# A two-layer transformer kernel: a scan's C-row loads, B parts and softplus are reordered, and the second softplus is kept partly in PSUM

## The chip, the cores and the metric

The kernel runs on one core of a Trainium2 chip. The time is the device time of one execution in microseconds (us), from the first to the last instruction and what lies around them. The engines are named as in the profile: PE is TensorE, DVE is VectorE, ACT is ScalarE, POOL is GpSimd, SP is SyncE, which issues the transfers.

## The reference

Two layers work on x, float32, of shape 2 x 1024 x 128, each with a mixer and a feed-forward part behind a layer norm, each added to x. The change touches the third of these four parts, a selective scan over the 1024 positions, with 32 states for each of 128 channels:

```python
dt = jax.nn.softplus(jnp.einsum('bsd,ed->bse', x, dt_w) + dt_b)
A = -jnp.exp(log_A)
b = jnp.einsum('bsd,nd->bsn', x, B_w) + B_b
c = jnp.einsum('bsd,nd->bsn', x, C_w) + C_b

def step(h, inp):
    x_t, dt_t, b_t, c_t = inp
    A_bar = jnp.exp(A[None] * dt_t[..., None])
    h = A_bar * h + (dt_t * x_t)[..., None] * b_t[:, None, :]
    y = jnp.einsum('bdn,bn->bd', h, c_t) + D_skip * x_t
    return (h, y)
```

The first part is attention with 16 heads, the second a gated feed-forward layer with inputs rounded to a four-bit grid, the fourth a mixture of 8 experts of which 2 are chosen for each token.

## The kernel before

The whole program is one launch. Each engine has its own list of instructions, written out by hand, and waits on semaphores for what the other engines have done; an engine does its list in order, so whatever stands behind a waiting instruction waits too.

The scan is done channel by partition: a tile is 128 channels by 1024 positions. Batch and state together give 64 rounds, m = 0 to 63, called states below; m = 0 to 31 belong to batch 0. Each state goes through the engines like this:

- ACT makes the factor `abar` as an exponential of dt times a column of A (`factors`, L984).
- PE puts B's row, repeated over the partitions, into two of PSUM's eight banks (`fill`). In one form it multiplies a selector with three bfloat16 parts of B (L1754), and DVE then multiplies the result by dt*x (`inflow`, L1300). In the other form ("turned") ACT scales eight turned tiles of dt*x with B's columns (`scaled`, L1010, into one of two buffers `dtb`) and PE turns them into PSUM (L1749). States 0, 1, 2, 6, 10, 12, 15, 18 and 21 have the first form among the early ones.
- DVE does the recurrence along the positions as one instruction (`scan`, L1312).
- POOL multiplies the result by C's row (`outflow`, L811, into `hc`), which SP has loaded from DRAM, repeated over the partitions, into `cbr` (`load_c`, L714).
- PE adds `hc` up over the states in two further banks (`total`, L1795), always five states behind `fill`.

`abar`, `hst`, `hc` and `cbr` have four buffers each, used in turn. So factor m waits for scan m - 4, outflow m for `total` of m - 4, scan m for outflow m - 4, and the load of row m for outflow m - 4. `fill` of m waits for scan m - 2.

While batch 0's states run, batch 1 is made ready in between. Its dt is a softplus, max(z, 0) + ln(1 + exp(-|z|)), done in steps: `softplus_exp` on ACT (z, then Abs and Exp), `softplus_u` (1 + e, on DVE, L1266), `softplus_lost` (what 1 + e lost in rounding, DVE, L1276), `softplus_ln` (ACT, L972; it needs another function table than the exponentials around it), and `softplus_dt` (two DVE steps, L1281 and L1282). Then `inflow_factor` (DVE, L1287) makes dt*x. Its B is split into three bfloat16 parts by `first_parts` (ACT, L965), `b_rest` (DVE, L1271), `second_parts` (ACT, L977) and `b_lost` (DVE, L1292). Its C rows go to DRAM as one store (L718) once `bc_projected(3)` (DVE, L1259, behind scan 4) has made them. The places of these steps between the states are fixed by lines such as `if m == 14: second_parts(1)`.

In SP's list both stores stand ahead of all rows but the first four:

```python
for b in range(BATCH):
    sp.wait_ge(s_bc, 4 * (b + 1))
    ...
```

In the second half of the scan DVE also adds up batch 0's result (`add_scanned`, L1318), starts the last layer norm (L388 to L407), takes the rounding rest of the normed x (`lower_x`, L1352, which waits for ACT's L1056) and begins to choose the experts (`pick_two`, L1360 to L1371).

## Time and profile before

| What | Value |
|---|---|
| Time, median of 3 runs | 943.81 us (941.43 to 944.65) |
| The profiled execution | 943.99 us |
| Its span, first to last instruction | 942.2 us |
| Mean granted clock of TensorE | 0.934 of full speed |
| Busy: PE, DVE, ACT, POOL | 777.8, 788.3, 688.5, 239.9 us |
| The scan's first and last recurrence start at | 528.0 and 729.1 us |

The profile is of one execution. A busy time is the sum of an engine's instructions; register, branch, semaphore and transfer-issuing instructions are not counted. A row of a timeline may merge several like instructions that follow each other; its second number is then the time of all of them. Brackets at a row's end give how long the engine had been idle ahead of it and whose instruction ended that.

### The profile page before, as it was taken

The numbers are of one execution on the slowest core, as the hardware profiler recorded it, in microseconds if no ns is written. First come the engines' busy times: TensorE is split into PE (matmuls) and PEld (weight loads), VectorE is DVE, ScalarE is ACT, GpSimd is POOL, SyncE is SP. The second block draws the span as 40 slices with busy tenths as digits, with TensorE's granted clock in tenths as the row PEclk, the third lists the DMA queues.
The fourth block names the chain that finished last, engine by engine and source line by source line (L and its number), as shares of the span: only waits on it lengthen the run. The fifth ranks groups of instructions, "written<-read, shape, count | busy, mean of one in ns | idle before, by whom it ended". The sixth has DMA issues, their size and how long they took to land.

```text
span 942.2 us, 12528 instructions
## 1 busy us (share of the span) xinstructions
PE 777.8 (83%) x4257; PEld 411.2 (44%) x4272; DVE 788.3 (84%) x746; ACT 688.5 (73%) x1300; POOL 239.9 (25%) x133
## 2 busy tenths in 40 slices
PE   4689999999999999985565665766657877999998
PEld 2312222222112122223534454555657665888886
DVE  5997998899899998866949989999989764788864
ACT  2406888888788788783465796999996856888884
POOL 3800000000000000010100457897968401222100
PEclk9958999999999999997797788999998998999999
DMA  4313133221213110003002054454544303221111
GB/s 131 96 35 96 57 95 94 77 81 45 64 60 88 35 38 12 13 13 104 1 0 75 21 182 146 165 203 163 179 176 136 91 0 113 68 67 68 45 46 45
DMA packets 41687, 75.96 MB, mean 81 GB/s; under 512 B 7584, under 2 KB 25352, under 8 KB 40856
## 3 DMA queue, kind: packets, MB, share of 16 engines
q1 hardware_dynamic: 41624, 75.17, 25.0%
q8 instruction: 34, 0.56, 0.2%
q14 instruction: 29, 0.24, 0.1%
HBM read 64.99 MB, written 8.85 MB: 78 GB/s over the span
## 4 chain that ended last, share of the span: by engine, by line
PE 47%; DVE 24%; ACT 16%; issue 9%; DMA 2%; POOL 1%; DVEq 0%; ACTq 0%; POOLq 0%; SPq 0%
PE ps L1572 9%; PE ps L1597 9%; ACT dtb L1010 7%; DVE nmax_k L1180 7%; PE ps L1849 6%; PE ps L1850 6%; PE ps L1851 6%; PE ps L1543 4%; ACT abar L984 3%; DVE hst L1312 3%; DVE nmax L1177 3%; ACT prob L884 1%; PE ps L1650 1%; PE ps L1674 1%; PE ps L1749 1%
## 5 line engine op out<-in xcount | busy, mean ns | idle before, releaser
L884 ACT ACTIVATE prob<-ps 128x512 f32<-128x512 f32 x512 | 272.5, 598 | 92.0 <-PE ps L1572 90.0
L1180 DVE TENSOR_REDUCE nmax_k<-ps 128x2 f32<-128x1024 f32 x224 | 262.4, 1219 | 28.2 <-PE ps L1543 27.0
L811 POOL TENSOR_TENSOR hc<-hst,cbr 128x1024 f32<-128x1024 f32 x63 | 153.1, 2454 | 42.4 <-DVE hst L1312 23.6
L1572 PE MATMUL ps<-qs,ks 96*128 96x512 bf16 x512 | 160.1, 388 | 4.0 <-ACT prob L884 2.6
L1312 DVE TENSOR_TENSOR_SCAN hst<-abar,ps 128x1024 f32<-128x1024 f32 x64 | 143.1, 2274 | 6.7 <-PE ps L1749 4.2
L1597 PE MATMUL ps<-prob,vq 128*16 128x512 f32 x1024 | 134.9, 599 | 0.8 <-ACT prob L884 0.7
L1422 DVE TENSOR_TENSOR act_l<-act_t,act_h 128x1024 fp32r<-128x1024 f32 x64 | 86.4, 1362 | 39.2 <-ACT act_h L1108 39.2
L1010 ACT ACTIVATE dtb<-dtxt,bt 128x128 f32<-128x128 f32 x352 | 108.1, 411 | 0.9 <-PE ps L1749 0.9
L1104 ACT ACTIVATE act_t<-ps,b1t 128x512 f32<-128x512 f32 x128 | 81.9, 681 | 31.4 <-PE ps L1851 31.4
L1749 PE MATMUL ps<-ident,dtb 128*128 128x128 f32 x352 | 56.3, 303 | 57.4 <-DVE hst L1312 43.0
L1572 PEld LDWEIGHTS ps<-qs,ks 96*128 96x128 bf16 x512 | 34.1, 97 | 153.6 <-ACT prob L884 122.3
L984 ACT ACTIVATE abar<-dt,a_neg 128x1024 f32<-128x1024 f32 x64 | 72.5, 1158 | 2.7 <-DVE hst L1312 2.6
L1543 PE MATMUL ps<-km,qm 32*128 32x512 bf16 x448 | 67.5, 384 | 8.3 <-DVE nmax_k L1180 7.5
L1749 PEld LDWEIGHTS ps<-ident,dtb 128*128 128x128 f32 x352 | 42.8, 154 | 70.4 <-DVE hst L1312 51.9
L1795 PE MATMUL ps<-ident,hc 128*128 128x128 f32 x512 | 71.1, 286 | 0.7 <-DVE hc L1453 0.7
L1108 ACT ACTIVATE act_h<-act_t 128x1024 fp32r<-128x1024 f32 x64 | 67.9, 1061 | 2.0
L1795 PEld LDWEIGHTS ps<-ident,hc 128*128 128x128 f32 x512 | 63.6, 150 | 4.6 <-DVE hc L1453 0.9
L786 POOL COPY vq<-v 128x256 f32<-128x256 f32 x8 | 3.1, 399 | 243.9 <-PE ps L1597 243.9
L452 POOL TENSOR_SCALAR stat<-stat 128x8 f32<-128x8 f32 x8 | 2.8, 350 | 233.9 <-DVE stat L400 167.0
L1849 PE MATMUL ps<-act_h,w_l 128*128 128x512 f32 x128 | 52.0, 406 | 6.1 <-DVE act_l L1422 6.1
L1849 PE MATMUL ps<-xh,w_l 128*128 128x512 f32 x128 | 50.7, 396 | 3.2 <-ACT act_t L1104 2.2
L1850 PE MATMUL ps<-act_l,w_h 128*128 128x512 f32 x128 | 51.4, 402 | 0.0
(204 smaller groups left out, 1083.6 us busy)
## 6 DMA issues: line engine op xcount, KB each, us to landing
cbr<-s_dram SPq DMA_DIRECT2D x64, 512.0 KB, 4.0
gate<-c_dram SPq DMA_DIRECT2D x6, 1024.0 KB, 4.5
qs<-q_dram SPq DMA_DIRECT2D x16, 288.0 KB
ks<-k_dram SPq DMA_DIRECT2D x48, 96.0 KB
o_dram<-o_sb SPq DMA_DIRECT2D x16, 256.0 KB, 2.1
wf<-in_L_ffn_w SPq DMA_DIRECT2D x8, 256.0 KB, 5.2
wfq<-in_L_ffn_w SPq DMA_DIRECT2D x8, 256.0 KB, 5.2
gate<-c_dram SPq DMA_DIRECT2D x4, 512.0 KB, 4.2
```

Source lines behind the costliest of these rows:

```text
L811: nc.gpsimd.tensor_tensor(hc[:, m % RING], hst[:, m % RING], cbr[:, m % RING], ALU.mult).then_inc(s_hc, 1)
L884: nc.scalar.activation(prob[:, n % 8], ps[:, 4 + (first + n) % 3], ACT.Exp, scale=ATT_SCALE).then_inc(s_exp, 1)
L1010: ins = nc.scalar.activation(dtb[:, t % 2, k], dtxt[:, b, k], ACT.Copy, scale=bt[:, b, k, n:n + 1])
L1180: nc.vector.tensor_reduce(nmax_k[:, half, kk, 2 * pair:2 * pair + 2, qt], ps[:, 2 * pair:2 * pair + 2, :], AX.X, ALU.max, negate=True).the ...
L1312: nc.vector.tensor_tensor_scan(hst[:, m % RING], abar[:, m % RING], inflow_ps(m).rearrange("p k t -> p (k t)"), 0.0, ALU.mult, ALU.add).th ...
L1543: mm = nc.tensor.matmul(ps[:, 2 * pair + n], qm[p][rows, half, qt * P:(qt + 1) * P], km[p][rows, kk, :], start=True, stop=True)
L1572: nc.tensor.matmul(ps[:, 4 + (first + n) % 3], ks[p][:, kt // 4, j, kt % 4 * P:(kt % 4 + 1) * P], qs[p][:, half, j, :], start=True, stop=T ...
L1597: mm = nc.tensor.matmul(ps[32 * j:32 * j + VW, 7], vq[p][:, kt, j, :], prob[:, (4 * s + j) % 8], start=(kt == 0), stop=(kt == KT - 1))
L1749: mm = nc.tensor.transpose(ps[:, 2 * (m % 2) + k // 4, k % 4 * P:(k % 4 + 1) * P], dtb[:, t % 2, k], ident[:])
L1795: mm = nc.tensor.matmul(ps[:, 6 + k // 4, k % 4 * P:(k % 4 + 1) * P], hc[:, m % RING, k * P:(k + 1) * P], ident[:], start=False, stop=(n = ...
L1849: nc.tensor.matmul(dst, w_l, r_h, start=start, stop=False)
L1850: nc.tensor.matmul(dst, w_h, r_l, start=False, stop=False)
```

## The change

Six things are done.

- SP's list has the store of batch 1's C between the loads of row 15 and row 16, and the wait for it ahead of row 32.
- For batch 1, 1 + e and its logarithm are kept in banks 4 and 5 of PSUM (`grown`, `logs`) and no longer in `dtx` and `ln_u`; `softplus_u(1)` waits for `bc_projected(3)`, which read these banks.
- `softplus_lost(1)` stands right behind `softplus_u(1)`, ahead of state 5, and signals by a semaphore of its own, for which ACT waits ahead of `softplus_ln(1)`.
- `softplus_ln(1)` stands behind factor 7 and not behind factor 6; the first step of `softplus_dt` writes to `logs` and not to `dt`.
- On DVE `softplus_dt(1)` stands behind scan 9 (before: 8), `inflow_factor(1)` behind scan 11 (before: 10), `b_rest(1)` behind scan 12 (before: 13).
- On ACT `second_parts(1)` stands behind factor 17 (before: 14).

```diff
--- before.py
+++ after.py
@@ -286,6 +286,7 @@
         s_z = sem("s_z")
         s_e = sem("s_e")
         s_u = sem("s_u")
+        s_lost = sem("s_lost")
         s_ln = sem("s_ln")
         s_dt = sem("s_dt")
         s_bp = sem("s_bp")
@@ -360,6 +361,14 @@
 
             return parts[rows, u] if u < 6 else num_b[rows, PARTS * (u - 6) * BANK:PARTS * (u - 5) * BANK].rearrange("c (n t) -> c n t", t=BANK)
 
+        def grown(b):
+
+            return ps[:, 4:6].rearrange("p k t -> p (k t)") if b else dtx[:, 0:SEQ]
+
+        def logs(b):
+
+            return ps[:, 4:6].rearrange("p k t -> p (k t)") if b else ln_u[:]
+
         def inflow_ps(m):
 
             return ps[:, 2 * (m % 2):2 * (m % 2) + 2, :]
@@ -713,16 +722,18 @@
                 b, n = divmod(m, NSTATE)
                 sp.dma_start(cbr[:, m % RING], s_dram[b, n:n + 1].to_broadcast([P, SEQ])).then_inc(s_c[m % RING], 16)
 
-            for b in range(BATCH):
+            def store_c(b):
                 sp.wait_ge(s_bc, 4 * (b + 1))
                 sp.dma_start(s_dram[b], bc32[0:NSTATE, 1, b * SEQ:(b + 1) * SEQ]).then_inc(s_c_out[b], 16)
-                if b == 0:
-                    sp.wait_ge(s_c_out[0], 16)
-                    sp.wait_ge(s_quant, HID_PIECE[3] + 1)
-                    for m in range(RING):
-                        load_c(m)
-            sp.wait_ge(s_c_out[1], 16)
-            for m in range(RING, BATCH * NSTATE):
+
+            store_c(0)
+            sp.wait_ge(s_c_out[0], 16)
+            sp.wait_ge(s_quant, HID_PIECE[3] + 1)
+            for m in range(BATCH * NSTATE):
+                if m == NSTATE // 2:
+                    store_c(1)
+                if m == NSTATE:
+                    sp.wait_ge(s_c_out[1], 16)
                 load_c(m)
 
             def first_gates(b):
@@ -965,11 +976,10 @@
                 nc.scalar.activation(bcp[:, w], bc32[:, 0, w], ACT.Copy).then_inc(s_bp, 1)
 
             def softplus_ln(b):
-                w = slice(b * SEQ, (b + 1) * SEQ)
                 act.wait_ge(s_u, b + 1)
                 if b:
-                    act.wait_ge(s_dt, 2 * b)
-                nc.scalar.activation(ln_u[:], dtx[:, w], ACT.Ln).then_inc(s_ln, 1)
+                    act.wait_ge(s_lost, b + 1)
+                nc.scalar.activation(logs(b), grown(b), ACT.Ln).then_inc(s_ln, 1)
 
             def second_parts(b):
                 w = slice(b * SEQ, (b + 1) * SEQ)
@@ -1070,14 +1080,14 @@
                 if m == NSTATE:
                     act.wait_ge(s_dt, 3)
                 factors(m)
-                if m == 6:
+                if m == 7:
                     softplus_ln(1)
                 if m == 10:
                     first_parts(1)
-                if m == 14:
-                    second_parts(1)
                 if m == 16:
                     skipped(1)
+                if m == 17:
+                    second_parts(1)
                 if m == 20:
                     turned_dtx(1, 0)
                     turned_dtx(1, 1)
@@ -1263,7 +1273,9 @@
             def softplus_u(b):
                 w = slice(b * SEQ, (b + 1) * SEQ)
                 dve.wait_ge(s_e, 2 * b + 2)
-                nc.vector.tensor_scalar(dtx[:, w], dt[:, w], 1.0, None, ALU.add).then_inc(s_u, 1)
+                if b:
+                    dve.wait_ge(s_bc, 2 * CHUNKS)
+                nc.vector.tensor_scalar(grown(b), dt[:, w], 1.0, None, ALU.add).then_inc(s_u, 1)
 
             def b_rest(b):
                 w = slice(b * SEQ, (b + 1) * SEQ)
@@ -1273,13 +1285,14 @@
             def softplus_lost(b):
                 w = slice(b * SEQ, (b + 1) * SEQ)
                 dve.wait_ge(s_u, b + 1)
-                dve_step(nc.vector.scalar_tensor_tensor(dt[:, w], dtx[:, w], 1.0, dt[:, w], ALU.subtract, ALU.subtract))
+                nc.vector.scalar_tensor_tensor(dt[:, w], grown(b), 1.0, dt[:, w], ALU.subtract, ALU.subtract).then_inc(s_lost, 1)
+                dve.wait_ge(s_lost, b + 1)
 
             def softplus_dt(b):
                 w = slice(b * SEQ, (b + 1) * SEQ)
                 dve.wait_ge(s_ln, b + 1)
-                dve_step(nc.vector.tensor_tensor(dt[:, w], ln_u[:], dt[:, w], ALU.subtract))
-                nc.vector.scalar_tensor_tensor(dt[:, w], zt[:, w], 0.0, dt[:, w], ALU.max, ALU.add).then_inc(s_dt, 1)
+                dve_step(nc.vector.tensor_tensor(logs(b), logs(b), dt[:, w], ALU.subtract))
+                nc.vector.scalar_tensor_tensor(dt[:, w], zt[:, w], 0.0, logs(b), ALU.max, ALU.add).then_inc(s_dt, 1)
 
             def inflow_factor(b):
                 w = slice(b * SEQ, (b + 1) * SEQ)
@@ -1346,6 +1359,7 @@
             scan(4)
             bc_projected(3)
             softplus_u(1)
+            softplus_lost(1)
             def lower_x(c):
                 w = slice(c * BANK, (c + 1) * BANK)
                 dve.wait_ge(s_xh, c + 1)
@@ -1386,14 +1400,12 @@
                 if m == NSTATE:
                     dve.wait_ge(s_dt, 2 * BATCH)
                 inflow(m)
-                if m == 6:
-                    softplus_lost(1)
                 scan(m)
-                if m == 8:
+                if m == 9:
                     softplus_dt(1)
-                if m == 10:
+                if m == 11:
                     inflow_factor(1)
-                if m == 13:
+                if m == 12:
                     b_rest(1)
                 if m == 18:
                     b_lost(1)
```

## Rows read from the trace of the kernel before

**Rows 1.** Stage: length, busy PE, PEld, DVE, ACT, POOL (instructions), clock, DMA, GB/s.
```profile
604.00:690.00 86.00, 58.11 (x444) 49.77 (x450) 83.21 (x48) 86.00 (x214) 75.61 (x34) 0.98 0.53 185
```

**Rows 2.** Timeline of DVE in the ramp: start us, us, engine, line, operation, tiles.
```profile
542.61 1.39 DVE L1259 TENSOR_SCALAR bc<-ps,cols 128x512 f32<-128x512 f32 x2
543.91 0.68 DVE L1266 TENSOR_SCALAR dtx<-dt 128x1024 f32<-128x1024 f32 x1
546.22 2.29 DVE L1312 TENSOR_TENSOR_SCAN hst<-abar,ps 128x1024 f32<-128x1024 f32 x1 [1.62 <-PE ps L1749]
550.12 1.23 DVE L1300 TENSOR_TENSOR ps<-dtx,ps 128x1024 f32<-128x1024 f32 x1 [1.61 <-PE ps L1754]
551.26 1.22 DVE L1276 SCALAR_TENSOR_TENSOR dt<-dtx,dt 128x1024 f32<-128x1024 f32 x1
...
557.89 2.29 DVE L1312 TENSOR_TENSOR_SCAN hst<-abar,ps 128x1024 f32<-128x1024 f32 x1 [0.92 <-PE ps L1749]
560.10 3.00 DVE L1281 TENSOR_TENSOR dt<-ln_u,dt 128x1024 f32<-128x1024 f32 x1
563.12 3.25 DVE L1282 SCALAR_TENSOR_TENSOR dt<-zt,dt 128x1024 f32<-128x1024 f32 x1
566.30 2.27 DVE L1312 TENSOR_TENSOR_SCAN hst<-abar,ps 128x1024 f32<-128x1024 f32 x1
...
571.93 1.20 DVE L1287 TENSOR_TENSOR dtx<-dt,xt 128x1024 f32<-128x1024 f32 x1
...
582.33 2.29 DVE L1312 TENSOR_TENSOR_SCAN hst<-abar,ps 128x1024 f32<-128x1024 f32 x1
...
588.40 2.29 DVE L1312 TENSOR_TENSOR_SCAN hst<-abar,ps 128x1024 f32<-128x1024 f32 x1 [0.33 <-PE ps L1749]
592.45 2.29 DVE L1312 TENSOR_TENSOR_SCAN hst<-abar,ps 128x1024 f32<-128x1024 f32 x1 [1.76 <-ACT abar L984]
...
599.46 4.47 DVE L1312 TENSOR_TENSOR_SCAN hst<-abar,ps 128x1024 f32<-128x1024 f32 x2
```

**Rows 3.** Timeline of POOL in the ramp.
```profile
531.46 4.68 POOL L811 TENSOR_TENSOR hc<-hst,cbr 128x1024 f32<-128x1024 f32 x2 [1.39 <-DVE xc L407]
...
551.60 7.73 POOL L811 TENSOR_TENSOR hc<-hst,cbr 128x1024 f32<-128x1024 f32 x3 [9.81 <-DMA cbr<-s_dram]
559.64 5.66 POOL L811 TENSOR_TENSOR hc<-hst,cbr 128x1024 f32<-128x1024 f32 x2 [0.31 <-PE ps L1795]
```

**Rows 4.** Timeline of ACT in the ramp.
```profile
547.19 1.28 ACT L972 ACT_TABLE_LOAD   x1
...
556.59 1.14 ACT L984 ACTIVATE abar<-dt,a_neg 128x1024 f32<-128x1024 f32 x1
...
559.97 2.17 ACT L984 ACTIVATE abar<-dt,a_neg 128x1024 f32<-128x1024 f32 x2
...
573.13 1.14 ACT L984 ACTIVATE abar<-dt,a_neg 128x1024 f32<-128x1024 f32 x1
582.34 1.05 ACT L977 ACTIVATE bcp<-bc 64x1024 bf16<-64x1024 f32 x1 [8.07 <-DVE bc L1271]
```

**Rows 5.** Timeline of SP's queue in the ramp.
```profile
547.53 50.59 SPq L714 DMA_DIRECT2D cbr<-s_dram  x18
```

**Rows 6.** Timeline of PE, the matmuls of state 0's total.
```profile
548.24 1.41 PE L1795 MATMUL ps<-ident,hc 128*128 128x128 f32 x8
```

**Rows 7.** Timeline of DVE in the scan's second half.
```profile
636.05 2.29 DVE L1312 TENSOR_TENSOR_SCAN hst<-abar,ps 128x1024 f32<-128x1024 f32 x1 [0.47 <-PE ps L1749]
...
644.34 1.22 DVE L1318 TENSOR_TENSOR x<-x,ps 128x1024 f32<-128x1024 f32 x1 [0.38 <-PE ps L1795]
...
671.27 2.36 DVE L407 TENSOR_TENSOR xc<-xc,stat 128x1024 f32<-128x1024 f32 x1
...
701.28 2.02 DVE L1367 TENSOR_TENSOR is<-key,top 128x64 f32<-128x64 f32 x1
```

**Rows 8.** Waits of DVE from 604 to 732 us: total, times, longest.
```profile
DVE xl L1352 <- ACT xh L1056: 1.5, 2, 1.2
```

## Prediction

> **What bounds the kernel now.** I read the page first, then the stage table, then the timelines of VectorE (DVE), ScalarE (ACT), GpSimd (POOL), SyncE's queue (SP) and TensorE (PE) through the scan's ramp, last the second half of the scan. States are numbered 0 to 63 as m in the code: 0 to 31 are batch 0, the rest batch 1. All edits lie between 542 and 604 us, where batch 0's states 5 to 20 run and batch 1's softplus, B parts and C rows are made beside them.
>
> In the stage table [rows 1] the reader should see that ACT is busy for all of 604 to 690 and DVE for 83.21 of those 86 us: two engines that set the pace together, so a gain is only kept if both come earlier. In the ramp neither is full. On DVE [rows 2] count two things. First, bracketed idle time: 1.62 ahead of scan 5, 1.61 ahead of inflow 6, 0.92 ahead of scan 8, 0.33 and 1.76 ahead of scans 16 and 17, together 6.24 us. Second, work that is too long: the two steps of `softplus_dt(1)` take 3.00 and 3.25, while L1276 and L1287, of the same size and also with two operands in SBUF, take 1.22 and 1.20. During the long ones POOL ran two outflows in 5.66 us [rows 3], where two undisturbed ones took 4.68; so both engines stretch when they meet. Scan 8 has one operand in SBUF and one in PSUM, ran beside a POOL outflow too, and took its usual 2.29. ACT [rows 4] has one hole: 8.07 us until `b_rest(1)`, which DVE does after scan 13, lets `second_parts(1)` go; it stands behind state 14's factors, and everything of state 15 on queues behind it. The idle time ahead of scan 17 ends with a late factor from ACT: that hole paid out. POOL waits 9.81 us for C's row 4 [rows 3], since SP issues it [rows 5] only after batch 1's store.
>
> **The change, part by part.**
>
> *Rows of C no longer behind the store.* SP would issue row 4 when outflow 0 ends, 531.46 + half of 4.68, about 533.8, instead of 547.53. But outflow 4 also waits for `total(0)`, whose matmuls run at 548.24 for 1.41 [rows 6]. So it starts at about 549.75 instead of 551.60: 1.85 us for POOL, not 9.81. Scan 8, the first that needs outflow 4 out of the ring, starts at 557.89, long after either end (552.1 or 554.2). No DVE row waits for POOL. Worth 0 on DVE; what moves is where POOL's outflows stand against DVE's instructions. The store of batch 1 now sits between rows 15 and 16 on SP; row 32 waits for it, 16 states later, and row 16 queues behind a 0.3 us issue. Cost 0; without that slack it would be a row's landing of 4 us.
>
> *`softplus_u(1)` and `softplus_lost(1)`.* The first now writes PSUM. It took 0.68 from SBUF to SBUF; the nearest row with PSUM is L1259 at half the size, two for 1.39. Bounds 0.68 and 1.39; I take 1.22, the time of nearly every other 1024-wide DVE row, so +0.55. A page of the Trainium skill speaks against the edit here (VectorE: DVE Perf Modes, Why PSUM operands drop a tier): a single-source fp32 instruction loses its doubled rate when an operand is in PSUM. Row L1266 against L1300 is in line with that; were 0.68 kept, the sum below would be 7.55 instead of 7.0. `softplus_lost(1)`, 1.22, moves from behind inflow 6 to ahead of scan 5, into DVE's idle 1.62. Scan 5 then starts at 546.6 instead of 546.22, inflow 6 still waits for PE until 550.12, and scan 6 starts at 551.30 instead of 552.51. Two new waits of DVE on its own last result cost the overlap of neighbours, about 0.1 each (L1266 starts 0.09 before the row ahead of it ends): +0.2, bounds 0 and 0.4. Behind them stands only scan 5.
>
> *`softplus_dt(1)` with one operand in PSUM.* By the scan's row, and by L1300 (1.23, the same kind of operands), POOL no longer stretches it: 2.45 instead of 6.25, −3.8. Bounds: −3.8, and 0 if it stretches as before. It also moves by one scan, behind scan 9.
>
> *`softplus_ln(1)` one state later on ACT.* The same instructions in another order: the table load, Ln and second load stand behind factor 7 instead of ahead of state 7's work. The load, 1.28 [rows 4], occurs twice either way. So factor 8 ends when it did, 556.59 + 1.14 = 557.73, but state 7's work is 3.6 us earlier. DVE runs scans 6 and 7 from 551.30 to 555.8, waits 2.0 for factor 8, scans to 560.1, and waits 1.0 for factor 9 (559.97 + half of 2.17 = 561.06). Scan 9 ends at 563.35 and `softplus_dt` at 565.85, where before scan 9 ended at 568.57: 2.7 us gained.
>
> *`second_parts(1)` behind factor 17, `b_rest(1)` behind scan 12.* Factor 17 itself waits for scan 13, so `b_rest` is done when ACT comes to it: the 8.07 us hole goes. Factor 14 ends at 574.27 as before, and ACT goes straight on; its queue reaches state 23's products about 7.8 us earlier. `b_lost(1)`, behind scan 18, waits for `second_parts(1)`; factor 18 stands behind that on ACT and scan 18 needs it, so nothing new is late. DVE's waits ahead of scans 16 and 17 vanish. DVE now runs without a gap from 561.1: scan 14 ends at 582.2 (before 584.62), scan 20 near 599.5 (before 603.8).
>
> *Idle time of DVE after:* 1.2 ahead of inflow 6, 2.0 and 1.0 ahead of scans 8 and 9, together 4.2 against 6.24: −2.0.
>
> *Moved two-SBUF steps.* `inflow_factor(1)`, `b_rest(1)` and `b_lost(1)` still read SBUF twice. Before, they started while POOL was idle (L1287: 1.20). With outflow 10 running from 569.4 to 571.8 and `inflow_factor` due at 571.55, it meets 0.25 of it; `b_lost` meets about as little. I take +0.4 for all; bounds 0 and three whole outflows, 3 × 2.35 = 7.05.
>
> Ramp: −2.0 − 3.8 + 0.55 + 0.2 + 0.4 = −4.65.
>
> *Behind the ramp.* ACT stands 7.8 us earlier, DVE 4.65, so ACT has 3.1 us more in hand. In the second half [rows 7] DVE waits for work that ACT was late with: 0.47 ahead of scan 33, 0.38 ahead of the sum of batch 0, 1.5 in two waits ahead of the rounded x [rows 8]: 2.35, less than 3.1. I take all of it; bounds 0 and −2.35. What follows the scan starts from its end, with nothing tied to a fixed time, so the gain carries through.
>
> Sum: −4.65 − 2.35 = −7.0. The profiled execution took 943.99, of which the span is 942.2 and 1.8 lies around it; it stands 0.2 above the median of 943.81. 943.99 − 7.0 = **937.0 us**.
>
> **Rivals.**
>
> *The stall only changes its place on ACT.* If state 15's work finds another wait, `skipped(1)` or the products' two buffers for example, DVE keeps what it has at scan 14, 2.4 us, and ACT gains no lead: 941.6. For it: ACT is the fuller engine up to 574. Against it: by the order of code none of ACT's instructions from 574 on waits for a scan that would not be done; factor 15 needs scan 11, due at 571.55.
>
> *POOL blocks other steps.* Slower is decided here. POOL, less late, stands closer behind each scan, and DVE's remaining two-SBUF steps meet it. Whoever starts first wins, as the stretched rows of both engines show. The place is DVE behind scans 11, 12 and 18, then the norm's scaling (2.36 where 1.2 is usual) and the expert choice (2.02 for a step of 64 elements, a sixteenth of the size that takes 1.2) [rows 7]; the price up to 2.35 at each meeting. Two full meetings more give 941.7; three, 944.0, are the point from which the gain is gone, and five, 948.7, would be slower beyond doubt. Against it: in each such step DVE starts at a scan's end, which is also what POOL waits for, so DVE tends to come first. The Trainium skill (SBUF — State Buffer, Who interferes with whom) has this as a lock held for a whole instruction, taken in issue order; by that rule alone a step can lose one whole outflow, never more, and the trace agrees (3.25 is under 2.35 + 1.22). The other way, the meetings in the second half may fall better: 1.1 + 1.8 us less in those two rows, with the ramp's 0.4, gives 933.7.
>
> *The change does nothing that lasts.* If PSUM operands stretch like SBUF ones, 3.8 is lost, and what the ACT hole gives, 3.2, remains: 940.8. If DVE in the second half also falls back, 943.
>
> **How the numbers follow.** A measurement of this kernel tells about 0.3%, 2.8 us, from no change: 941.0 and 946.6 are the bounds. Forecast with its own range 933.5 to 940.5: 0.68, all faster. Stall elsewhere on ACT: 0.11, no change. POOL's blocks: 0.14, half no change and half slower. No lasting effect: 0.07, of which 0.03 faster. So faster 0.71, same 0.22, slower 0.07. The range, 933.5 to 943.0, takes in the partial cases and leaves out the three or more extra meetings at one end, and luck beyond the two named steps at the other.
>
> **What would show it.** After: outflow 4 near 549.7; `softplus_dt(1)` with two steps of 1.2 to 1.3; the write of `softplus_u(1)` near 1.2; no 8 us hole ahead of L977's successor on ACT; DVE idle 2.0 and 1.0 ahead of scans 8 and 9; scan 20 ending 4 to 5 us earlier relative to scan 4; the waits for the rounded x gone; the whole scan about 7 us shorter. I am wrong if `inflow_factor(1)`, `b_rest(1)` or `b_lost(1)` show 2 us or more, if DVE still waits for factors beyond state 9, or if the stages behind the scan change their length.

## The result, and the profile after

In the first comparison the changed kernel took 942.23 us (median of 20 runs, 934.39 to 944.99) against 946.36 (20 runs of the kernel before, 941.43 to 951.44): a ratio of 0.9951, interval 0.9931 to 0.9971, or 4.1 us. Forecast were 7.0 us, and a level of 937.0. The profiled execution took 937.6 us, so two medians say 4.1 and two profiled executions (943.99 and 937.6) say 6.4. Most of what follows is about that gap.

First the ramp after the change, VectorE's timeline (start us, us, engine, line, operation, tiles, then idle time and what ended it). It answers to [rows 2]; L1325 is the recurrence, L1313 inflow.

```profile
528.22 2.28 DVE L1325 TENSOR_TENSOR_SCAN hst<-abar,ps 128x1024 f32<-128x1024 f32 x1
...
544.33 1.23 DVE L1278 TENSOR_SCALAR ps<-dt 128x1024 f32<-128x1024 f32 x1
545.60 1.22 DVE L1288 SCALAR_TENSOR_TENSOR dt<-ps,dt 128x1024 f32<-128x1024 f32 x1
546.85 2.29 DVE L1325 TENSOR_TENSOR_SCAN hst<-abar,ps 128x1024 f32<-128x1024 f32 x1
550.34 1.23 DVE L1313 TENSOR_TENSOR ps<-dtx,ps 128x1024 f32<-128x1024 f32 x1 [1.20 <-PE ps L1766]
...
557.99 2.29 DVE L1325 TENSOR_TENSOR_SCAN hst<-abar,ps 128x1024 f32<-128x1024 f32 x1 [1.92 <-issue]
561.44 2.29 DVE L1325 TENSOR_TENSOR_SCAN hst<-abar,ps 128x1024 f32<-128x1024 f32 x1 [1.17 <-PE ps L1761]
563.65 1.21 DVE L1294 TENSOR_TENSOR ps<-ps,dt 128x1024 f32<-128x1024 f32 x1
564.89 1.22 DVE L1295 SCALAR_TENSOR_TENSOR dt<-zt,ps 128x1024 f32<-128x1024 f32 x1
...
571.67 1.43 DVE L1300 TENSOR_TENSOR dtx<-dt,xt 128x1024 f32<-128x1024 f32 x1
...
576.59 1.22 DVE L1283 TENSOR_TENSOR bc<-bc,bcp 64x1024 f32<-64x1024 f32 x1
...
593.58 1.37 DVE L1305 TENSOR_TENSOR bcp<-bc,bcp 32x1024 bf16<-32x1024 f32 x1
594.98 4.46 DVE L1325 TENSOR_TENSOR_SCAN hst<-abar,ps 128x1024 f32<-128x1024 f32 x2
```

GpSimd's timeline there, against [rows 3]:

```profile
550.04 7.00 POOL L822 TENSOR_TENSOR hc<-hst,cbr 128x1024 f32<-128x1024 f32 x3 [8.02 <-PE ps L1807]
...
563.23 4.70 POOL L822 TENSOR_TENSOR hc<-hst,cbr 128x1024 f32<-128x1024 f32 x2 [2.88 <-PE ps L1807]
```

ScalarE's, against [rows 4]: no bracket stands at `second_parts(1)` (L987).

```profile
573.30 2.18 ACT L994 ACTIVATE abar<-dt,a_neg 128x1024 f32<-128x1024 f32 x2
575.38 2.44 ACT L1020 ACTIVATE dtb<-dtxt,bt 128x128 f32<-128x128 f32 x8
...
583.30 1.05 ACT L987 ACTIVATE bcp<-bc 64x1024 bf16<-64x1024 f32 x1
```

The reader should see four things. The two steps of `softplus_dt(1)` (L1294, L1295) take 1.21 and 1.22 where they took 3.00 and 3.25, though an outflow pair of 4.70 us runs beside them. Three idle times are left, 1.20, 1.92 and 1.17, together 4.29 (6.24 before); the third ended with TensorE's fill, at 561.41, 0.14 behind the factor that the forecast named for it (561.27). The hole of 8.07 us on ScalarE is gone. And GpSimd still idles 8.02 us ahead of outflow 4, now for `total(0)`: SP's rows are no longer what it waits for.

The stage table, against [rows 1] (length, busy PE, PEld, DVE, ACT, POOL, clock, DMA share, GB/s), and the second half of the scan on VectorE, against [rows 7]:

```profile
604.00:690.00 86.00, 62.29 (x453) 53.72 (x452) 83.90 (x46) 83.99 (x207) 75.19 (x34) 0.92 0.52 180
```

```profile
641.30 1.61 DVE L403 SCALAR_TENSOR_TENSOR xc<-stat,x 128x1024 f32<-128x1024 f32 x1
...
666.11 2.35 DVE L416 TENSOR_TENSOR xc<-xc,stat 128x1024 f32<-128x1024 f32 x1
...
680.21 2.29 DVE L1325 TENSOR_TENSOR_SCAN hst<-abar,ps 128x1024 f32<-128x1024 f32 x1 [1.75 <-PE ps L1761]
682.42 1.26 DVE L1366 TENSOR_TENSOR xl<-ps,xh 128x512 fp32r<-128x512 f32 x2
...
694.87 2.10 DVE L1381 TENSOR_TENSOR is<-key,top 128x64 f32<-128x64 f32 x1
...
707.03 2.29 DVE L1325 TENSOR_TENSOR_SCAN hst<-abar,ps 128x1024 f32<-128x1024 f32 x1 [0.51 <-PE ps L1761]
```

The waits that the forecast counted, 0.47, 0.38 and 1.5, are gone, but a new one of 1.75 stands ahead of scan 49, at 680.21. TensorE's timeline says why: at 674.16 eight transposes (L1761) took 1.97, where the groups of eight around them took 1.09, and the eight of the normed x (L475) took 1.68, at a granted clock of 0.83 in 660 to 680 (0.91 before).

```profile
670.71 1.09 PE L1761 MATMUL ps<-ident,dtb 128*128 128x128 f32 x8 [2.98 <-DVE hst L1325]
674.16 1.97 PE L1761 MATMUL ps<-ident,dtb 128*128 128x128 f32 x8 [1.05 <-DVE hst L1325]
...
677.63 1.68 PE L475 MATMUL ps<-ident,xc 128*128 128x128 f32 x8
679.14 1.04 PE L1761 MATMUL ps<-ident,dtb 128*128 128x128 f32 x8
```

From the first recurrence's start to the last one's, the scan took 194.44 us against 201.14: 6.7 shorter. It started at 528.22 against 527.99, and behind the last start came 213.14 against 213.07. So in this pair of executions the whole difference is in the scan, and it has nearly the size of the forecast.

### The profile page after: what moved, and what is told of

Its sections match the earlier page's. It is cut to its first block, busy times and chain, and to the rows that moved or that the text cites. A ratio compares the mean times of both kernels' runs of the same rounds, so it can differ in the third digit from the quotient of the medians.

```text
span 935.8 us, 12544 instructions
## 1 busy us (share of the span) xinstructions
PE 781.6 (84%) x4272; PEld 413.8 (44%) x4272; DVE 784.6 (84%) x746; ACT 688.4 (74%) x1300; POOL 237.7 (25%) x133
## 4 chain that ended last, share of the span: by engine, by line
PE 48%; DVE 25%; ACT 13%; issue 10%; DMA 2%; POOL 2%; DVEq 0%; ACTq 0%; POOLq 0%; SPq 0%
PE ps L1584 9%; PE ps L1609 9%; DVE nmax_k L1190 7%; PE ps L1861 6%; PE ps L1862 6%; PE ps L1863 6%; ACT dtb L1020 6%; DVE hst L1325 4%; PE ps L1555 4%; DVE nmax L1187 3%; ACT abar L994 3%; ACT prob L895 1%; PE ps L1662 1%; PE ps L1686 1%; PE ps L1761 1%
## 5 line engine op out<-in xcount | busy, mean ns | idle before, releaser
L822 POOL TENSOR_TENSOR hc<-hst,cbr 128x1024 f32<-128x1024 f32 x63 | 151.0, 2421 | 37.9 <-PE ps L1807 18.4
L1325 DVE TENSOR_TENSOR_SCAN hst<-abar,ps 128x1024 f32<-128x1024 f32 x64 | 142.7, 2272 | 6.1 <-PE ps L1761 3.4
L1761 PE MATMUL ps<-ident,dtb 128*128 128x128 f32 x352 | 54.3, 301 | 44.1 <-DVE hst L1325 35.6
L1807 PE MATMUL ps<-ident,hc 128*128 128x128 f32 x512 | 73.5, 293 | 0.7 <-DVE hc L1465 0.7
L1807 PEld LDWEIGHTS ps<-ident,hc 128*128 128x128 f32 x512 | 65.5, 153 | 5.1 <-issue 1.2
L1761 PEld LDWEIGHTS ps<-ident,dtb 128*128 128x128 f32 x352 | 43.2, 154 | 55.0 <-DVE hst L1325 44.8
```

The costliest lines, as they stand in the source:

```text
L822: nc.gpsimd.tensor_tensor(hc[:, m % RING], hst[:, m % RING], cbr[:, m % RING], ALU.mult).then_inc(s_hc, 1)
L1325: nc.vector.tensor_tensor_scan(hst[:, m % RING], abar[:, m % RING], inflow_ps(m).rearrange("p k t -> p (k t)"), 0.0, ALU.mult, ALU.add).th ...
L1761: mm = nc.tensor.transpose(ps[:, 2 * (m % 2) + k // 4, k % 4 * P:(k % 4 + 1) * P], dtb[:, t % 2, k], ident[:])
L1807: mm = nc.tensor.matmul(ps[:, 6 + k // 4, k % 4 * P:(k % 4 + 1) * P], hc[:, m % RING, k * P:(k + 1) * P], ident[:], start=False, stop=(n = ...
```

## The experiments

In what follows "the scan" is that distance, and the times in brackets are lowest and highest run. The kernel before ran beside every group of runs; a ratio is to those runs.

**A second copy.** The changed kernel, nothing edited.

> The changed kernel once more. In its first trace the scan (from the start of the first recurrence to the start of the last) takes 194.4 us against 201.1 before. Theory A: the shorter ramp is there in every execution, and what differs between executions is TensorE's granted clock in other stages. Then the scan of this trace takes 194 to 195 us again whatever the total, and if the total is near 945 the 7 us more stand in stages behind or ahead of the scan, with a lower granted clock there. Theory B: in the longer executions VectorE and GpSimd meet otherwise inside the scan. Then a total near 945 comes with a scan near 201 us.

Measured: 938.44 us (933.52 to 940.39, 6 runs), ratio 0.9902 (0.9872 to 0.9932), against 946.95 (29 runs); scan 194.47, start 528.18. The scan is the same; the gain is now 8.5 us. No execution near 945 came up.

**Each part alone.** First the kernel before with SP's new order only:

```diff
-                if b == 0:
-                    sp.wait_ge(s_c_out[0], 16)
...
-            sp.wait_ge(s_c_out[1], 16)
-            for m in range(RING, BATCH * NSTATE):
+            for m in range(BATCH * NSTATE):
+                if m == NSTATE // 2:
+                    store_c(1)
```

> The kernel before with the new order of the C rows alone. Theory A (as predicted): no VectorE row waits for a row of C, so the scan takes 201 us, within 1, outflow 4 starts near 549.7 instead of 551.6, and the time is that of the kernel before within 0.3%. Theory B: GpSimd's earlier outflows are worth something by themselves or make the stretched softplus steps meet it otherwise; then the scan differs from 201.1 by 2 us or more.

Measured: 943.48 (940.41 to 949.45), ratio 0.9967 (0.9944 to 0.999); scan 199.89, 1.25 shorter. VectorE's timeline:

```profile
556.95 2.02 DVE L1278 SCALAR_TENSOR_TENSOR dt<-dtx,dt 128x1024 f32<-128x1024 f32 x1
...
565.82 1.86 DVE L1283 TENSOR_TENSOR dt<-ln_u,dt 128x1024 f32<-128x1024 f32 x1
567.72 3.36 DVE L1284 SCALAR_TENSOR_TENSOR dt<-zt,dt 128x1024 f32<-128x1024 f32 x1
```

The softplus is stretched in other places: `softplus_lost` takes 2.02 while `softplus_dt` loses 1.0 of its stretch. That SP's order does this is not shown, since the next run has a like difference without it. Then the kernel before with B's parts later, and nothing else:

```diff
-                if m == 14:
-                    second_parts(1)
+                if m == 17:
+                    second_parts(1)
...
-                if m == 13:
+                if m == 12:
```

> The kernel before with B's parts moved alone (second_parts(1) behind factor 17, b_rest(1) behind scan 12). Theory A: ScalarE's hole of 8.07 us goes, VectorE loses its waits ahead of scans 16 and 17 (2.1 us) and then the 2.35 us of later waits for ScalarE, while softplus_dt stays stretched at 6.25: scan 196.5 to 199 us, that is 2 to 4.5 us less. Theory B, the hole was filled by waiting for VectorE anyway and costs nothing: scan 201 us.

Measured: 942.79 (938.28 to 946.19), ratio 0.9959 (0.9937 to 0.9981); scan 196.46, 4.7 shorter. There was no wait ahead of scans 16 and 17. But not all of the 4.7 belongs to the edit. Its first edited place is behind scan 12, and this execution had reached scan 9 already 1.16 sooner than the kernel before (37.15 against 38.31 us behind the first recurrence). VectorE idled 1.16 ahead of scan 5 (1.62 before), and the softplus was stretched otherwise than before, 3.12 and 4.85 instead of 1.22 and 6.25:

```profile
554.06 3.12 DVE L1276 SCALAR_TENSOR_TENSOR dt<-dtx,dt 128x1024 f32<-128x1024 f32 x1
...
563.78 1.59 DVE L1281 TENSOR_TENSOR dt<-ln_u,dt 128x1024 f32<-128x1024 f32 x1
565.40 3.26 DVE L1282 SCALAR_TENSOR_TENSOR dt<-zt,dt 128x1024 f32<-128x1024 f32 x1
```

From scan 12 on, 3.5 us were gained (149.12 against 152.64). So one profile of the same code can differ by over 1 us here, and the 1.25 of the run with SP's order alone can't be told from that. Last, the changed kernel with the operands back in SBUF:

```diff
-            return ps[:, 4:6].rearrange("p k t -> p (k t)") if b else dtx[:, 0:SEQ]
+            return dtx[:, b * SEQ:(b + 1) * SEQ]
...
-            return ps[:, 4:6].rearrange("p k t -> p (k t)") if b else ln_u[:]
+            return ln_u[:]
...
+                    act.wait_ge(s_dt, 2 * b)
```

> The changed kernel with 1 + e and its logarithm of batch 1 in SBUF, as before, and every place in the lists as after. Theory A: the two steps of softplus_dt(1) meet GpSimd's outflows 8 and 9 and take 3 to 3.6 us each instead of 1.2, softplus_u(1) takes 0.68 again: the scan is 3.3 to 4.5 us longer than the changed kernel's 194.4, 197.7 to 198.9. Theory B: in their new place the steps do not meet GpSimd, and PSUM is worth nothing: scan 194 us.

Measured: 944.91 (939.67 to 949.4), ratio 0.997 (0.9944 to 0.9997); scan 199.06, 4.6 longer than with PSUM. With the same order of work the stretch is back on VectorE's timeline:

```profile
566.68 1.86 DVE L1295 TENSOR_TENSOR ln_u<-ln_u,dt 128x1024 f32<-128x1024 f32 x1
568.57 3.27 DVE L1296 SCALAR_TENSOR_TENSOR dt<-zt,ln_u 128x1024 f32<-128x1024 f32 x1
```

That is 2.7 us in the softplus, less 0.5 that `softplus_u` gains in SBUF (0.69); the other 2.4 lie in the second half, with waits of 1.1 for the rounded x and two of 1.12 for TensorE among them. That VectorE's lateness brings these back is not shown: the fourth copy below has two of 1.12 as well. The scan is also longer than with B's parts alone (196.46), so the new order of the softplus without PSUM showed no gain in these two executions.

**Each part left out.** The changed kernel with the old order on SP:

```diff
+            for b in range(BATCH):
...
+                if b == 0:
...
+                    for m in range(RING):
+                        load_c(m)
+            sp.wait_ge(s_c_out[1], 16)
+            for m in range(RING, BATCH * NSTATE):
```

> The changed kernel with the old order on SP: row 4 of C again behind batch 1's store. Theory A (the rows gave GpSimd time and VectorE nothing): outflow 4 starts about 2 us later, near 23.6 us after the first recurrence against 21.8, and the scan, first recurrence to last, keeps 194.4 within 1.0. Theory B (the rows carry part of the gain, because GpSimd's outflows now meet VectorE's steps elsewhere): the scan is 1.5 us or more longer, 196 to 197.

Measured: 939.89 (934.85 to 945.15), ratio 0.9959 (0.993 to 0.9988); scan 194.49. Outflow 4 started at 550.40, waiting for its row, 22.1 us after the first recurrence and not 23.6, and the scan did not notice. With the other parts in place SP's new order is worth nothing. The changed kernel with B's parts at their old places:

```diff
+                if m == 14:
+                    second_parts(1)
...
-                if m == 17:
-                    second_parts(1)
...
-                if m == 12:
+                if m == 13:
```

> The changed kernel with second_parts(1) back at state 14 and b_rest(1) back behind scan 13. Theory A (the hole on ScalarE is what the later place of B's second parts removed, and VectorE paid for it): the hole on ScalarE returns with 5 to 8 us, VectorE waits about 2 us ahead of scans 16 and 17 and again for late work of ScalarE in the second half (1.5 to 2.35), and the scan takes 198 to 199. Theory B (with the softplus earlier the hole is covered): 194.4 to 195.4.

Measured: 942.76 (938.09 to 945.64), ratio 0.9963 (0.9937 to 0.9989); scan 200.09, 5.6 longer, a little more than expected. The hole is back on ScalarE's timeline:

```profile
578.79 1.05 ACT L987 ACTIVATE bcp<-bc 64x1024 bf16<-64x1024 f32 x1 [5.66 <-DVE bc L1283]
```

VectorE's timeline shows that it pays for the hole at scan 17, and that the late waits return:

```profile
588.90 2.29 DVE L1325 TENSOR_TENSOR_SCAN hst<-abar,ps 128x1024 f32<-128x1024 f32 x1 [2.06 <-ACT abar L994]
...
683.48 0.69 DVE L1366 TENSOR_TENSOR xl<-ps,xh 128x512 fp32r<-128x512 f32 x1 [1.23 <-ACT xh L1066]
684.44 0.69 DVE L1366 TENSOR_TENSOR xl<-ps,xh 128x512 fp32r<-128x512 f32 x1 [0.27 <-ACT xh L1066]
```

Up to state 21 the hole costs 2.2 us (75.08 against 72.84). The other 3.4 lie behind it, where the fourth copy below lost 2.1 without the hole. In single profiles B's parts alone came to 4.7 (3.5 from their first edited place on), the rest without them to 1.1, all together to 6.7. That the parts help each other fits these numbers and is not shown, since the scans of one kernel differ by up to 2.6 (below).

**One state less for ScalarE.** The changed kernel with state 8 no longer turned, which takes its products from ScalarE and gives VectorE an inflow:

```diff
-            return m >= TURNED_FROM and (m % 3 != 0 if 12 <= m < NSTATE else m % 4 != 2)
+            return m >= TURNED_FROM and m != 8 and (m % 3 != 0 if 12 <= m < NSTATE else m % 4 != 2)
```

> The changed kernel with state 8 no longer among the turned ones: ScalarE makes one set of products less, and VectorE one inflow more, in the place where it waits 1.92 and 1.17 us ahead of scans 8 and 9. Theory A (VectorE's remaining idle time in the ramp is ScalarE's lateness): the scan gets about 2 us shorter, 192.4, and the median falls by as much. Theory B (the added inflow, 1.21, fills the idle time and what comes after is bound by VectorE): 194.4 to 195.6.

Measured: 939.64 (934.35 to 942.04), ratio 0.9934 (0.9907 to 0.9961); scan 192.72. The waits ahead of scans 8 and 9 are gone, as theory A has it; 1.04 and 0.27 for the rounded x come back later. The median is no better than that of copies of the changed kernel (the next one ran beside it, with 937.15).

**A third copy.**

> The changed kernel a third time, to pool its runs. Theory A (the scatter of some 10 us between runs lies wholly ahead of the scan, where the change touches nothing): the scan takes 194.4 within 0.4 whatever the total, what follows it 213.1, and the profiled time is the start of the scan + 194.4 + 213.1 + 1.8. Theory B (the scan itself scatters, and 194.4 was a good draw): a scan of 196 to 199 in an execution near 942 to 945.

Measured: 937.15 (934.83 to 945.47), ratio 0.9937 (0.9905 to 0.997); scan 193.16, start 526.91, behind it 212.93. Theory A missed, since the scan is 1.2 under its 194.4: the scan scatters too. The profiled execution has the lowest of the twelve times, while four others took 943 to 945.5; what those look like stayed open.

**Work for TensorE where it waits.** If the granted clock of TensorE ahead of the scan sets the scatter, keeping TensorE busy there should take it away. Matmuls of the identity that nobody reads went into free banks in three places, in the kernel before and in the changed one:

```diff
+            keep_busy(60, 6)
             project_out(1)
...
             down(0)
+            keep_busy(50, 4)
             turn_hidden(1)
...
             down(2)
+            keep_busy(50, 4)
             turn_hidden(3)
```

`after_warm_more` has 10 more ahead of each of `gate_up(5)` to `gate_up(7)`, and `after_warm_m8` is with state 8 unturned.

> The kernel before, with extra matmuls of the identity on TensorE in three places ahead of the scan where it waits (60 before project_out(1), 50 each before turn_hidden(1) and turn_hidden(3)); their results are never read. Theory A (level and scatter of the runs come from the granted clock between 440 us and the scan): the clock there stays higher, the scan starts 3 to 7 us earlier than at 528, the scan itself keeps 201.1 within 1.5, and the runs scatter by less than 6 us instead of 10 to 13. Theory B (the scatter has another source, or the clock falls anyway): the scan starts at 528 or later, since the extra work is in the way, and the scatter stays.

> The changed kernel with the same extra matmuls. Theory A: the same earlier start of the scan as in before_warm, a scan of 193.2 to 194.5, so a median 6 to 7.5 us below before_warm, now without the scatter over it. Theory B (the change gains 4.1 us, as the first two medians had it, and the traces flatter it): a median 3 to 5 us below before_warm.

> after_warm with 10 extra matmuls more ahead of each of the last three pairs of the first projection of batch 1's second half, where TensorE waits for ScalarE 2 to 3 us at a time. Theory A: the clock holds through 470 to 500 too, the scan starts 1 to 3 us earlier than in after_warm. Theory B: the extra work delays these projections and the scan starts as in after_warm or up to 2 us later.

> after_warm with state 8 unturned as in after_m8. Theory A (one set of ScalarE's products less is a lasting gain): the scan takes 192.7, 0.5 to 1.7 less than in after_warm, and the median falls by as much. Theory B (the 1.7 us between after_m8 and two of the three profiles of the changed kernel lie within what TensorE's clock does to the scan, since the third profile had 193.16): no difference that can be told.

Measured, in that order: 950.51 (944.54 to 954.0; ratio 1.0056, 1.0026 to 1.0086), 940.98 (934.59 to 946.62; 0.9955, 0.9926 to 0.9984), 941.84 (936.66 to 948.77; 0.9971, 0.9944 to 0.9999) and 941.5 (939.9 to 946.09; 0.9974, 0.995 to 0.9998). Scans: 201.17, 194.0, 195.66, 191.0. The clock held at 1.00 from 400 to 480 us, but one extra matmul took 0.226 us and 60 of them 13.56, more than the gap of 9.9. No start of the scan came earlier: 528.52, 533.01, 535.92 and 537.11. That the length of the extra work ate a gain is likely and not shown. The scatter stayed at 6 to 12 us. So with this dose the theory stays untested. After against before is 9.5 us in medians here, 7.2 in the scans. State 8 unturned shortened the scan again, by 3.0, and the median again did not follow.

**The same with a dose that fits**, and a fourth copy of the changed kernel beside them; `after_dose_more` has 8 more ahead of each of `gate_up(6)` and `gate_up(7)`.

```diff
-            keep_busy(60, 6)
+            keep_busy(40, 6)
...
-            keep_busy(50, 4)
+            keep_busy(26, 4)
...
-            keep_busy(50, 4)
+            keep_busy(26, 4)
```

> The kernel before with the extra matmuls in fewer numbers (40, 26 and 26; one took 0.226 us in before_warm, so 9.0, 5.9 and 5.9 us for gaps of 9.9, 8.0 and 7.1). Theory A (stretch ahead of the scan is set by the granted clock): the scan starts 4 to 8 us earlier than at 528, near 520 to 524, and the median falls below 941. Theory B (the clock there does not set the path): the scan starts at 527 to 529 and the median stays at 945.

> The changed kernel with the same. Theory A: the scan starts as in before_dose, takes 193.2 to 194.5, the median is 5.5 to 8 us below before_dose and near 934. Theory B (a loss in the scan that the profiles did not show): the median is 3 to 5 us below before_dose.

> after_dose with 8 extra matmuls, 1.8 us, ahead of each of the last two pairs of the projection at 479 and 485, where TensorE waits 2.2 and 2.9 us for ScalarE. Theory A: the clock no longer falls between 480 and 500, the scan starts up to 3 us earlier than in after_dose and the runs scatter by less than in after_dose. Theory B: as after_dose.

> The changed kernel once more. Theory A: a scan of 193 to 194.6 wherever it starts; runs of 942 to 946 are those with the lower mean granted clock (0.922 to 0.927), runs of 934 to 938 those with 0.928 to 0.934. Theory B: a scan of 196 or more in an execution near 942 to 945.

Measured: `before_dose` 945.72 (939.68 to 949.75; ratio 0.9982, 0.9958 to 1.0005), `after_dose` 940.74 (937.9 to 942.21, 7 runs; 0.9935, 0.9909 to 0.9961), `after_dose_more` 938.66 (935.67 to 943.93, 7 runs; 0.9917, 0.9887 to 0.9946). Scans 201.22, 194.47, 195.0; starts 533.77, 531.93, 528.86, not the 520 to 524 expected. In `before_dose` the clock was 0.91 in 440 to 460 and 0.83 in 460 to 480 (0.76 and 0.74 without the extra work), and then 0.74 in 480 to 500 (0.91 without); the projections at 497.61 took 8.25 us. That the stretch can be mended with extra matmuls is not shown. The medians of `before_dose` and `after_dose` are 5.0 apart, what theory B had (3 to 5), on 12 and 7 runs; their scans are 6.75 apart, what theory A had. The profiled execution of `after_dose_more` took 942.04 although its scan started early: 216.3 us came behind the last start, 3.2 more than in the changed kernel's first profile, at a clock of 0.89 in 728 to 760 (0.95 in `after_dose`). So executions differ behind the scan too.

The fourth copy settled more: 941.02 (934.38 to 945.25), ratio 0.9937 (0.991 to 0.9964), and at last an execution of the upper kind, 943.67 us. Stages of the changed kernel's first profile (937.6) and of this one (columns as in [rows 1]):

```profile
480.00:500.00 20.00, 14.67 (x53) 8.05 (x51) 13.88 (x14) 11.57 (x23) 0.96 (x2) 0.91 0.00 1
```

```profile
480.00:500.00 20.00, 16.02 (x34) 8.25 (x33) 9.72 (x9) 8.72 (x19) 1.08 (x2) 0.52 0.00 0
```

And TensorE's timeline, again the first profile and then the fourth copy:

```profile
491.31 1.09 PE L475 MATMUL ps<-ident,xc 128*128 128x128 f32 x8 [0.68 <-ACT b1t L1032]
493.14 5.42 PE L1736 MATMUL ps<-xt,ssm_t 128*128 128x512 f32 x12 [0.74 <-ACT xt L486]
502.65 2.94 PE L1686 MATMUL ps<-wd_t,hid_t 128*128 128x128 f32 x24 [2.76 <-ACT hid_t L932]
```

```profile
492.92 1.97 PE L475 MATMUL ps<-ident,xc 128*128 128x128 f32 x8 [0.68 <-ACT b1t L1032]
495.58 8.26 PE L1736 MATMUL ps<-xt,ssm_t 128*128 128x512 f32 x12 [0.69 <-ACT xt L486]
507.93 4.57 PE L1686 MATMUL ps<-wd_t,hid_t 128*128 128x128 f32 x24 [2.78 <-ACT hid_t L932]
```

The same instructions of the same kernel took 1.97 for 1.09, 8.26 for 5.42 and 4.57 for 2.94. The scan started at 532.64 (4.42 later), took 195.78 (1.34 more), and 213.48 (0.34 more) came behind: 6.10 of the 6.07 us between the two executions. So some three quarters of this difference lie ahead of the scan and its edited states, and a quarter in it and behind. The scan of 195.78 lies between the two theories.

It tells more when it is split at the recurrence of state 21, where the ramp ends. Up to there the four copies took 72.84, 72.86, 71.97 and 72.09 (77.55 before, 77.47 in `before_warm`, 77.62 in `before_dose`), from there on 121.60, 121.61, 121.19 and 123.70 (123.59, 123.70 and 123.60). So the fourth copy kept the gain in the ramp and had none behind it. VectorE's waits in its second half are together 3.41, nearly the 3.51 of the kernel before:

```profile
685.06 0.69 DVE L1366 TENSOR_TENSOR xl<-ps,xh 128x512 fp32r<-128x512 f32 x1 [0.42 <-ACT xh L1066]
686.02 0.69 DVE L1366 TENSOR_TENSOR xl<-ps,xh 128x512 fp32r<-128x512 f32 x1 [0.27 <-ACT xh L1066]
...
695.64 2.29 DVE L1325 TENSOR_TENSOR_SCAN hst<-abar,ps 128x1024 f32<-128x1024 f32 x1 [1.12 <-PE ps L1761]
698.41 0.23 DVE L1374 COPY lg<-ps 128x64 f32<-128x64 f32 x1 [0.48 <-PE ps L1829]
...
712.80 2.29 DVE L1325 TENSOR_TENSOR_SCAN hst<-abar,ps 128x1024 f32<-128x1024 f32 x1 [1.12 <-PE ps L1761]
```

The mean granted clock of a run goes with its time: in these twelve runs, 0.927 to 0.932 for 934.4 to 938.8 us and 0.920 to 0.927 for 943.3 to 945.3.

## Why the prediction was right or wrong

**Right: the ramp, almost step by step.** Forecast -4.65, measured -4.71 (first recurrence to the one of state 21: 77.55 before, 72.84 after); the other three copies had -4.7, -5.6 and -5.5 against the same profile of the kernel before. The terms:

| Term | Forecast | Measured |
|---|---|---|
| `softplus_dt(1)` in PSUM | 2.45 us, -3.8 | 1.21 + 1.22, -3.8 |
| Idle time of VectorE | 1.2, 2.0 and 1.0 | 1.20, 1.92 and 1.17 |
| `softplus_u(1)` into PSUM | 1.22 (+0.55) | 1.23 |
| `inflow_factor`, `b_rest`, `b_lost` | +0.4 together | 1.43, 1.22, 1.37: +0.3 over the 1.20, 1.32, 1.22 before |
| VectorE's waits on its own results | +0.2 | +0.2, what the other terms leave |
| Outflow 4 starts | 549.75 | 550.04 |
| Scan 20 ends | near 599.5 | 599.44 |

SP's new order was rightly costed at nothing; `after_no_rows` shows it (194.49 without it). `after_sbuf` shows the contention term: in SBUF the two steps take 5.13, in PSUM 2.43, at the same place in the order, with outflows beside both. The Trainium skill (SBUF — State Buffer, Who interferes with whom) says that a VectorE instruction with at most one SBUF input, outside the two-port modes, does not contend with GpSimd; L1294 and L1295 beside the outflows of 4.70 agree.

**Right in size in three of four copies, wrong in its path: behind the ramp.** Forecast -2.35, measured -1.99 in the first profile (123.59 to 121.60). The three waits went, but the waits between 604 and 729 fell only from 3.51 (seven) to 2.26 (1.75 and 0.51), 1.25 less, because TensorE was late at scan 49 in a stretch at the lower clock. Another 0.66 came from one step of the expert choice, 0.91 before and 0.25 after, that is no longer stretched; other stretched steps cost 0.45 more. About 0.5 is spread over rows too small to name. That waits fall by what ScalarE has in hand held; that nothing takes their place did not. In the fourth copy the term was nothing (123.70): the waits for the rounded x were back with 0.69, and TensorE's had grown.

**Wrong: the step from one execution to the kernel's time.** The sum starts from the profiled execution's 943.99, which "stands 0.2 above the median of 943.81", and "the gain carries through"; so 937.0 was given as the time and 0.3% as what a measurement can tell. The measured 942.23 is 5.2 higher: 2.4 of that is the base (946.36 where the sum had 943.99), and 2.9 is the gain, 4.1 for 7.0. The median of three was a low draw: over all 141 runs of the kernel before the median is 945.91 (940.28 to 953.26), 2.1 higher. The four copies of the changed kernel, 50 runs, have a median of 939.15 (933.52 to 945.47), 2.2 above the forecast: the level was off by as much as the base was. And the runs of the changed kernel lie in two heaps, 28 at 940.4 or below and 22 at 941.5 or above, so a median falls into either by chance: 942.23, 938.44, 937.15 and 941.02 for the same kernel. In the first comparison 12 of 20 were in the upper heap, so 4.1 us was seen. The four ratios, 0.9951, 0.9902, 0.9937 and 0.9937, have a mean of 0.9932, 6.4 us of 945.9; the difference of the pooled medians is 6.8, of the means 5.8 (945.84 and 940.09); the lowest runs differ by 6.8. The profiled scans say 6.7: 201.14, 201.17 and 201.22 in three profiles with the old scan (two of them with extra matmuls ahead of it), 194.44, 194.47, 193.16 and 195.78 in the four of the changed kernel, a mean of 194.46.

So most of the missing 3 us lies in which heap the first median fell into; pooled, 5.8 to 6.8 of the forecast 7.0 are there. The mechanism's size was right to 0.3 us in the scan of the first pair. The step that failed is that one profiled execution stood for the kernel. Its base was one with an early start of the scan (528), where starts of 527 to 534 occur with the same code ahead. And the gain does not carry through every execution: in the fourth copy's the term behind the ramp was nothing, and the scan started 4.42 later.

**The rivals.** The stall did not move elsewhere on ScalarE in the ramp: its next idle time is 2.01 at 649.09, for TensorE, and no row of VectorE waited for ScalarE from there to the scan's end. GpSimd's outflows blocked no other step by a whole outflow: 1.43 and 1.37 are the largest in the ramp, and L416 and L1381 kept their 2.35 and 2.10. That nothing lasts is excluded by the scans.

**Open.** Whether the last 0.9 us between the pooled means (5.8) and the scans (6.7) is scatter or a small loss of the changed kernel in the executions of the upper heap; the one profile of such an execution has a scan 1.3 above the mean. And what decides which clock a run gets.

**A better version.** None was shown. `after_m8` has the shortest scan beside its comparison (192.72, and 191.0 with extra matmuls), but over 11 and 12 runs no better median.

## What to carry to other kernels

A profile prices an edit far better than it prices a kernel: take the gain from the stage, and ask how the profiled execution stands in many runs before turning it into a time, above all where identical code ahead of the edit starts the stage at times 7 us apart. Where the runs of a kernel fall into two heaps, compare heap with heap or pool many runs, since the median of 20 can fall on either side. When a step with two SBUF operands meets GpSimd, move one operand to PSUM; when an engine waits in order for another's step, move the wait behind work that is ready, and try the edits together, since here those without the second came to 1.1 us of 6.7. But before a difference of 1 us between two profiles is put down to an edit, look where it arises: in `b_only` 1.16 us stood ahead of the first edited place.

## What the runs showed of the hardware

- TensorE's granted clock falls and rises at different places in executions of the same kernel, between its two levels (1.2 and 2.4 GHz), in a stretch in which TensorE keeps waiting for other engines; the twelve projection matmuls took 5.42 or 8.26 us. The Trainium skill (TensorE: Matmul & The Clock Gate, What's actually happening) has these two levels and says that the number of matmuls which the same kernel runs at the lower level, from its start, differs from run to run; the two profiles show such a difference in the midst of the kernel. Between the fastest and the slowest of 50 runs lie 12 us, 1.3%; the clock's part in that is shown for two executions only.
- In `after_warm` extra matmuls kept the clock up where they ran (1.00 from 400 to 480) and not behind: 0.74 in 480 to 500.
- A VectorE step with two SBUF operands beside GpSimd's outflows took anything from 1.3 to 3.4 us for the usual 1.2, and which step it hit changed from one execution to the next: 1.22, 3.00 and 3.25 before, 2.02, 1.86 and 3.36 with SP's order alone, 3.12, 1.59 and 3.26 with B's parts alone, although the last run's code is the same up to there.
